# Four-layer graph network: vector work of the scores stage reordered, one affine step moved to ScalarE, output stores cut by batch

**Profiler page.** How to read it: one execution, slowest core, us unless ns; L and a number is a source line. 1 busy time by engine, 2 the same in 40 slices (tenths; PEclk the granted TensorE clock), 3 DMA queues, 4 the chain that set the end, 5 groups by cost and what they waited for, 6 DMA issues and landing times. The chain is left out here.

```text
span 2111.3 us, 36104 instructions
## 1 busy us (share of the span) xinstructions
PE 1760.1 (83%) x9135; PEld 1399.2 (66%) x9135; DVE 1665.4 (79%) x6975; ACT 1197.1 (57%) x2946; POOL 121.8 (6%) x343
## 2 busy tenths in 40 slices
PE   3689898988958874499869999996899889889884
PEld 2566676766633332377658888885779778878874
DVE  5899999999998987788886666663777888788773
ACT  1255555555436764277736666665666666666662
POOL 0001011101000000100021112100000000000000
PEclk7555555555559998699979999998999999999996
DMA  4200000000000000000001112112001110110111
GB/s 108 75 1 0 0 0 0 0 0 0 0 1 1 1 1 0 0 3 8 6 4 21 30 20 60 29 21 60 1 15 27 41 18 23 41 41 8 34 21 20
DMA packets 48509, 39.04 MB, mean 18 GB/s; under 512 B 6493, under 2 KB 42014, under 8 KB 48158
## 3 DMA queue, kind: packets, MB, share of 16 engines
q1 hardware_dynamic: 48414, 37.91, 8.5%
HBM read 20.59 MB, written 17.30 MB: 18 GB/s over the span
## 5 line engine op out<-in xcount | busy, mean ns | idle before, releaser
L1852 ACT ACTIVATE x<-ls_gates,ls_lbias 128x256 f32<-128x256 f32 (+2 forms) x624 | 304.1, 563 | 76.5 <-PE ls_gates L1814 48.5
L1781 PE MATMUL ls_gates<-ls_Xhi,ls_Wih_hi 128*128 128x256 f32 (+2 forms) x624 | 214.1, 355 | 55.4 <-DVE ls_Xhi L1951 45.5
L1781 PE MATMUL ls_gates<-ls_Xhi,ls_Wih_lo 128*128 128x256 f32 (+2 forms) x624 | 210.0, 348 | 0.0
L1781 PEld LDWEIGHTS ls_gates<-ls_Xhi,ls_Wih_hi 128*128 128x128 f32 x624 | 128.6, 206 | 68.5 <-DVE ls_Xhi L1951 49.8
L646 ACT ACTIVATE eig_mu<-eig_pS,tiny 128x1 f32<-128x1 f32 x126 | 33.0, 262 | 243.6 <-PE eig_pS L713 243.6
L1781 PE MATMUL ls_gates<-ls_Xlo,ls_Wih_hi 128*128 128x256 f32 (+2 forms) x624 | 141.9, 346 | 2.1 <-DVE ls_Xlo L1956 1.9
L1898 ACT ACTIVATE x<-x 128x512 f32<-128x512 f32 (+2 forms) x144 | 70.2, 487 | 126.0 <-DVEq L1937 126.0
L720 PE MATMUL eig_pP<-IAQ,eig_u 128*128 128x128 f32 x252 | 96.6, 485 | 45.8 <-DVE eig_u L497 43.8
L1781 PEld LDWEIGHTS ls_gates<-ls_Xhi,ls_Wih_lo 128*128 128x128 f32 x624 | 128.8, 206 | 7.9
L1575 ACT ACTIVATE g_lane<-g_B 128x512 f32<-128x512 f32 x128 | 76.4, 597 | 100.3 <-PE g_B L1656 45.5
L720 PEld LDWEIGHTS eig_pP<-IAQ,eig_u 128*128 128x128 f32 x252 | 60.6, 299 | 102.6 <-DVE eig_u L497 102.6
(11 more groups left out here) (491 smaller groups left out, 4860.0 us busy)
## 6 DMA issues: line engine op xcount, KB each, us to landing
rest<-x SPq DMA_DIRECT2D x128, 64.0 KB, 2.4
x<-rest SPq DMA_DIRECT2D x8, 1024.0 KB, 5.0
out<-x SPq DMA_DIRECT2D x256, 32.0 KB
scratch<-g_lane SPq DMA_DIRECT2D x64, 8.0 KB
x<-in_Wih SPq DMA_DIRECT2D x1, 1024.0 KB, 4.8
x<-in_Whh SPq DMA_DIRECT2D x1, 1024.0 KB, 6.8
L_W<-in_L_W SPq DMA_DIRECT2D x2, 128.0 KB
g_sm_s<-scratch SPq DMA_DIRECT2D x1, 256.0 KB, 2.8
```

The costliest lines, as they stand in the source:

```text
L1781: return nc.tensor.matmul(G[l][:, q, 0:n].rearrange("p (w b) -> p w b", b=LB), Wx[w][:, w0 + q * P:w0 + (q + 1) * P], view(X(i, l, part), ...
L1852: return nc.scalar.activation(g[l][GATE[q]][:, 0:n], G[l][:, GATE[q], 0:n], ACT.Tanh if q == "g" else ACT.Sigmoid, bias=bias[:, (skip - 1) ...
```

**Timings so far.**

| what | value |
|---|---|
| time, median of 3 runs (lowest to highest) | 2114.45 us (2109.65 to 2114.69) |
| time of the profiled execution | 2113.07 us |
| its span | 2111.3 us |
| TensorE matmul busy | 1760.1 us (83%) |
| VectorE busy | 1665.4 us (79%) |
| ScalarE busy | 1197.1 us (57%) |
| GpSimd busy | 121.8 us (6%) |
| stores `out<-x` | 256 of 32.0 KB |
| stores `scratch<-g_lane` | 64 of 8.0 KB |
| score stage, first query product to last edge product | 881.4 to 1056.1 us |

**Task.**

```python
def _L0_gnn_ref(features, A, ...):
    ...
    h = relu(_batchnorm(x @ W1.T + b1, g1, be1))
    out = h @ W2.T + b2
    return _batchnorm(out, g2, be2).reshape(b, n, -1)

def _L1_gnn_ref(H, W_lin, W_val, a, W_out, A0, src, dst):
    Xq, Xv = (H @ W_lin.T).reshape(bt, n, h, dh), (H @ W_val.T).reshape(bt, n, h, dh)
    e = einsum('behd,hd->beh', leaky_relu(Xq[:, src] + Xq[:, dst], 0.2), a) + log(A0[src, dst] + 1e-8)[None, :, None]
    e_t = e.transpose(1, 0, 2)
    ex = exp(e_t - segment_max(e_t, src)[src])
    attn = ex / segment_sum(ex, src)[src]
    Y = segment_sum(attn[..., None] * Xv[:, dst].transpose(1, 0, 2, 3), src)
    return Y.transpose(1, 0, 2, 3).reshape(bt, n, d) @ W_out.T

x = x + L0(relu(layernorm(x)), adj)
x = x + L1(relu(layernorm(x)), adj)      # x: 128 batches x 128 nodes x 128
x = x + L2(relu(layernorm(x)), adj)      # eigenvectors of adj
x = x + L3(relu(layernorm(x)), adj)      # two products, then LSTMs over windows
```

**Change tried.** In `scores`: `y` is done by VectorE for pair 0 alone and by ScalarE (behind the square root, ahead of the copy of `z`) for the others. On VectorE the copies of lane 1 of the query and value products move from ahead of the norm statistics to between the statistics and the scale. The score product `s` is written to the bank of `yT` and no longer to that of `hT`, with its waits changed to suit. Softmax groups 0 and 1 are shifted together one turn later, group 0 is weighed one turn later, and the shift of group 2 moves from the last turn of `scores` to the first of `layers`. In `lstms`, a lane's 16 stores of 8 partitions each become 8 stores, one for each batch, of 16 partitions each.

```diff
@@ scores, VectorE
-                if name == "y":
+                if name == "y" and isinstance(k, int) and k == 0:
@@
-                    if name == "qv":
+                    if name == f"qv {l}":
@@
-                if name == "softmax" and isinstance(k, int) and k >= PAIRS - 4:
+                if name == "softmax" and isinstance(k, int):
                     if k == PAIRS - 3:
+                        softmax_shift(nc, v, link, T, M, 0)
+                        softmax_shift(nc, v, link, T, M, 1)
+                    if k == PAIRS - 2:
                         softmax_weigh(nc, v, link, T, M, 0)
-                    else:
-                        softmax_shift(nc, v, link, T, M, {PAIRS - 4: 0, PAIRS - 2: 1, PAIRS - 1: 2}[k])
-
-            piped(v, 5, [(4, "z"), (1, "add"), (3, "qv"), (1, "statistics"), (1, "scale"), (4, "softmax"), (0, "y")], run, link, PAIR + NORM_STATISTICS + NORM_SCALE + PAIR)
+
+            piped(v, 5, [(4, "z"), (1, "add"), (3, "qv 0"), (1, "statistics"), (3, "qv 1"), (1, "scale"), (4, "softmax"), (0, "y")], run, link, PAIR + NORM_STATISTICS + NORM_SCALE + PAIR)
@@ scores, ScalarE
+                if name == "y" and not (isinstance(k, int) and k == 0):
+
+                    a.sem_inc(T["passed_a"], 1)
+                    for l in range(PAIR):
+                        nc.scalar.activation(y[l][:, :], big[:, bass.ds(of_pair(k, l), CH)], ACT.Identity, bias=T["bn2"][:, 1, 0:1],
+                                             scale=T["bn2"][:, 0, 0:1]).then_inc(S["y"], 1)
@@
-                    nc.scalar.activation(sc[:, :], first[PAIR - 1][:, 1, :], ACT.Copy).then_inc(S["sk"], 1)
+                    nc.scalar.activation(sc[:, :], first[PAIR - 1][:, 0, :], ACT.Copy).then_inc(S["sk"], 1)
@@
-                if name == "exp" and isinstance(k, int) and k >= PAIRS - 4 and k != PAIRS - 3:
-                    softmax_exp(nc, a, M, {PAIRS - 4: 0, PAIRS - 2: 1, PAIRS - 1: 2}[k])
-
-            piped(a, 5, [(2, "h 0"), (3, "qv 0"), (2, "h 1"), (3, "qv 1"), (4, "keep"), (4, "s"), (2, "hT"), (1, "root"), (3, "z"), (4, "exp")], run)
+                if name == "exp" and isinstance(k, int) and k == PAIRS - 3:
+                    softmax_exp(nc, a, M, 0)
+                    softmax_exp(nc, a, M, 1)
+
+            piped(a, 5, [(2, "h 0"), (3, "qv 0"), (2, "h 1"), (3, "qv 1"), (4, "keep"), (4, "s"), (2, "hT"), (1, "root"), (0, "y"), (3, "z"), (4, "exp")], run)
@@ scores, TensorE
                     if name == "yT":
+                        if l == PAIR - 1 and not (isinstance(k, int) and k < 4):
+
+                            p.wait_ge(S["sk"], k - 3)
@@
                     if name == "hT":
                         p.wait_ge(S["h"], mark(k, l))
-                        if l == PAIR - 1 and not (isinstance(k, int) and k < 2):
-
-                            p.wait_ge(S["sk"], k - 1)
@@
                 if name == "s":
                     p.wait_ge(S["leak"], mark(k, PAIR - 1))
+                    if not (isinstance(k, int) and k == PAIRS - 1):
+
+                        p.wait_ge(S["qd"], mark(k + 1, 0))
                     for l, j, row in rows:
-                        last = nc.tensor.matmul(first[PAIR - 1][row:row + Q32, 1, :], T["ahead"][:, :], zl[l][:, j * CH:(j + 1) * CH], start=True, stop=True)
+                        last = nc.tensor.matmul(first[PAIR - 1][row:row + Q32, 0, :], T["ahead"][:, :], zl[l][:, j * CH:(j + 1) * CH], start=True, stop=True)
@@ layers, VectorE, first turn
                         softmax_weigh(nc, v, link, T, M, 1)
+                        softmax_shift(nc, v, link, T, M, 2)
                         softmax_shift(nc, v, link, T, M, 3)
@@ layers, ScalarE, first turn
+                    softmax_exp(nc, a, M, 2)
                     softmax_exp(nc, a, M, 3)
@@ lstms, SyncE
-                    for t in range(NB):
-                        sp.dma_start(out[i * (LLANES * LB) + l * LB:i * (LLANES * LB) + (l + 1) * LB, t:P:NB, :],
-                                     xr[i % 2][t * LB:(t + 1) * LB, l * W:(l + 1) * W].rearrange("b (j d) -> b j d", d=P)).then_inc(stored, 16)
+                    for b in range(LB):
+                        sp.dma_start(out[i * (LLANES * LB) + l * LB + b, :, :].rearrange("(j t) d -> t j d", t=NB),
+                                     xr[i % 2][b:P:LB, l * W:(l + 1) * W].rearrange("t (j d) -> t j d", d=P)).then_inc(stored, 16)
```

More of the change, by code:

```diff
@@ L1402, in softmax_shift @@
         v.wait_ge(M["shifted"], g)
-        v.wait_ge(M["weighted"], max(g - 1, 1))
+    if g > 1:
+        v.wait_ge(M["weighted"], 2)
     link(nc.vector.tensor_tensor(s, s, T["logw"][:, :], ALU.add))
@@ L1413, in softmax_weigh @@
     v.wait_ge(M["exp"], g + 1)
+    v.wait_ge(M["shifted"], g // 2 * 2 + 2)
     if g:
-        v.wait_ge(M["shifted"], min(g + 2, GROUPS))
         v.wait_ge(M["weighted"], g)
@@ L1992, in _ @@
                     sp.wait_ge(res, part_of(i, 1, l))
-                    for t in range(NB):
-                        sp.dma_start(out[i * (LLANES * LB) + l * LB:i * (LLANES * LB) + (l + 1) * LB, t:P:NB, :],
-                                     xr[i % 2][t * LB:(t + 1) * LB, l * W:(l + 1) * W].rearrange("b (j d) -> b j d", d=P)).then_inc(stored, 16)
+                    for b in range(LB):
+                        sp.dma_start(out[i * (LLANES * LB) + l * LB + b, :, :].rearrange("(j t) d -> t j d", t=NB),
+                                     xr[i % 2][b:P:LB, l * W:(l + 1) * W].rearrange("t (j d) -> t j d", d=P)).then_inc(stored, 16)
                 if i + 2 < LTURNS:
-                    sp.wait_ge(stored, 16 * NB * LLANES * (i + 1))
+                    sp.wait_ge(stored, 16 * LB * LLANES * (i + 1))
                     load(i + 2)
-            sp.wait_ge(stored, 16 * NB * LLANES * LTURNS)
+            sp.wait_ge(stored, 16 * LB * LLANES * LTURNS)
 def build(nc, D, scratch, rest, out):
```

**After the run.** The kernel now needs 1.3% less time.

The kernel takes 2085.21 us (median) against 2113.18 us before: a ratio of 0.9867, with a 95% interval of 0.9850 to 0.9884.

A forecast was written before the change was run, and what follows sets the result against it. TensorE was taken to nearly bound the steady score turns, and one queue's store issues the end. Terms -6.5 - 2 + 2.6 - 11 = -17 us from 2114.45 gave 2098 us, range 2090 to 2107.

The forecast's parts named there:

- the account of the steady turn: Score stage: TensorE, idle 0.54 us of a 10.79 us turn, nearly bounds it; both gaps (0.25 and 0.29 us) should close.
- the twelve turns: Steady turns of the score stage: some 13 turns saving about 0.5 us each, 6.5 us in all.
- the fill: Three filling turns of the score stage: taking 1.0 us of y out of their chain saves perhaps 2 us.
- the drain: Last turns of the score stage, where its pipeline runs out: gives and takes about the same, forecast 0 us.
- the moved shift: First turn of the next pipeline: a softmax shift ahead of the residual add, for which the norm waits, costs 2.6 us.
- the end: Store queue at the kernel's end: 16 issues taking 10 to 12 us instead of 32 in 23.64 us; 11 us saved.
- y moves to ScalarE, which has room: Steady score turns: VectorE begins the leaky step only after 1.01 us of y; moving y closes TensorE's 0.25 us gap.
- this hold-up: ScalarE, score turns: y ahead of z's copy delays the leaky step some 0.5 us a turn; part of the slower case, 0.02.

**Why the prediction was too small.**

The change saves 28.0 us of 2113: 13.75 us in the score stage and 13.7 us in the stores at the end, less about 1.8 us for the softmax shift that moved. Direction and places were right, but 17 us were forecast. The step that failed is the account of the steady turn (1); the other terms were mis-sized (2 to 6). Against the forecast the twelve turns gave 1.8 us more, the fill 2.05, the drain 1.4, the moved shift 0.8 and the end 2.7.

1. *TensorE nearly bounds the turn, and closing its two gaps (0.25 and 0.29 us) pays.* This step failed. TensorE was busy for 10.27 of the 10.81 us of a turn:

```profile
961.54:972.35 10.81, 10.27 (x58) 7.83 (x57) 9.42 (x32) 8.21 (x19) 0.00 (x0) 1.00 0.01 3
```

Behind the stretch stand its length and TensorE's busy time. But the turn was closed by a loop: leaky step on VectorE, query products of both lanes on TensorE, copy of lane 1 on VectorE, statistics, root, scale, y, next leaky step, 10.80 us in all, with 0.71 us of it VectorE's wait for the product of lane 1 and 0.35 us its wait for the root. With the score product in another bank alone, which closed the gap of 0.29 us, the kernel took as long as before (ratio 1.0003, 0.9993 to 1.0012). With lane 1's copies moved behind the statistics alone, which takes the wait for the product out of the loop, the turn fell to 10.44 us and the kernel to 0.9964 of its time. The prediction does not count this reorder at all, and it is what opens the stage. The whole change without it, that is, with the two moves that the prediction does count, has a turn of 10.99 us, longer than the 10.79 us before, and gains no more than the stores alone bring (0.9945 of the time before, against 0.9932). So it was luck that the 6.5 us forecast for the turns came near the 8.3 us measured. With the reorder TensorE's own order is the limit, or nearly so (109.13 of 110 us busy), and then the bank pays: 10.15 us a turn against 10.57 with the score product put back in hT's bank alone. The Trainium skill, "Perfetto Trace Analysis", section "Identifying the Most-Contended Engine", says that the matmul busy share is not a good measure of how close TensorE is to its roofline. No run here measures that roofline; what these turns show is that a share of 95% (10.27 of 10.81) went with an engine whose closed gap was worth nothing.

2. *Closing both gaps gives 0.5 us a turn, 6.5 us in all.* The size was off: the turn lost 10.79 - 10.15 = 0.64 us, and twelve turns 8.3 us, since the first of them lost more (11.27 us at a granted clock of 0.94 before, 10.12 us at 1.00 after). The gap shown as 0.29 us cost 0.48 us. From the start of the hT transposes to the start of z it is 1.41 us with the gap and 0.93 without, because two runs of four transposes take 0.66 and 0.63 us, with 0.29 between them, where one run of eight takes 1.10:

```profile
975.88 0.66 PE L1311 MATMUL g_B<-IAQ,g_lane 128*128 128x128 f32 x4
976.83 0.63 PE L1311 MATMUL g_B<-IAQ,g_lane 128*128 128x128 f32 x4 [0.29 <-ACT g_lane L1283]
977.29 3.62 PE L1326 MATMUL g_B<-GT,g_lane 128*128 128x256 f32 x16
```

3. *y moves to ScalarE, which has room; that closes the 0.25 us and gives 2 us in the fill.* Wrong in the steady turns: with y put back on VectorE the turn is 10.02 us, and with y on ScalarE 10.15, because there it stands ahead of the copy of z, for which the leaky step then waits 0.99 us. The prediction named this hold-up as a way to be wrong and priced it at 0.5 us a turn; it cost 0.13. In the fill the move is right, but not by itself. The fill took 30.55 us before, 29.57 with all but the reorder, 29.47 with all but the move of y, and 26.50 with the whole change: it needs both, and the 4.05 us cannot be shared out between them.

4. *The drain gives and takes the same.* It became 1.4 us shorter, 36.22 us for 37.63. With the score product put back in hT's bank alone it took 37.57 us. The softmax groups were reordered there too (group 0 is shifted one turn later and group 1, other than the description of the change says, one turn earlier); no run shows that order alone.

5. *The softmax shift that moves into the next pipeline costs 2.6 us, since the residual add stands behind it.* The residual add came 2.74 us later, but part of that was given back. In the second turn VectorE had waited 0.71 us for TensorE's output ahead of that add, and no longer does; the second add follows the first after 17.9 us instead of 18.9. Before, then after:

```profile
1096.12 0.69 DVE L1497 TENSOR_TENSOR x<-x,g_B 128x512 f32<-128x512 f32 x1 [0.71 <-PE g_B L1631]
```

```profile
1084.12 1.28 DVE L1509 TENSOR_TENSOR x<-x,g_B 128x512 f32<-128x512 f32 x2
```

Over eight profiles, four of each, the next pipeline takes 406.9 us on average (405.5 to 408.1) with the shift in its old place and 408.7 us (408.3 to 409.0) in the new one: 1.8 us.

6. *16 stores at 0.6 to 0.75 us take 10 to 12 us; 11 us saved.* The price was right, 0.64 us and 10.21 us in all, but the subtraction was not: 23.64 - 10.21 is 13.4 us, and even 12 us would have left 11.6. (The row that gave the 0.60 us is that of the 64 KB stores to the tensor `rest`; the stores to `scratch` are others, of 8 KB.) The end of the kernel became 13.7 us shorter, and the stores alone bring 14.5 us (ratio 0.9932, 0.9915 to 0.9949).

With the measured sizes the sum is -13.75 (score stage) + 1.8 - 13.7 = -25.7 us, inside the interval of the measured saving (24.5 to 31.7 us). The difference of 2 to 3 us to the median is within the spread of the LSTM stage, which took 611 to 615.5 us whatever the stores.

**What to carry to other kernels.**

When every engine of a software pipeline looks nearly full, follow one round of the loop through the engines' orders (who lets whom start, back to the same step) before counting the gaps of the fullest engine: a gap pays only if it lies on that loop, and moving one copy behind work that does not need it can be worth more than moving work to an idle engine. An operation moved to an engine with room must still find a place in that engine's order where nobody waits behind it; in these turns y ahead of the copy of z cost 0.13 us a turn. And where a kernel ends on one queue's issues, the number of issues times their length is the end, so count them first.

**What the runs showed of the hardware.**

A store of 16 partitions by eight pieces of 512 B takes 600 ns (median) to issue, less than the 697 ns of a store of 8 partitions by eight such pieces, though it has twice the pieces. The old stores, by line (the new ones stand in the section on the result):

```profile
L1994 SPq DMA_DIRECT2D out<-x x256: 697/697/996, 1566.0 to 2108.5; - x128
```

The Trainium skill, "DMA: Bandwidth & Descriptors", section "Why a DMA increments its semaphore by 16 and not by 1", says that a copy runs on the largest number of DMA engines up to 16 that divides the slowest dimension of both sides, and that the issuing sequencer itself writes the part of the semaphore's 16 that the others would have given. By that rule the old stores, of 8 rows, would have run on 8 engines and the new ones, of 16, on 16; the issue times agree in direction, but no run here shows that this is the reason.

The affine step y takes longer on ScalarE than on VectorE, 808 ns (median, kernel after) against 544 ns (median, kernel before) for 128x512:

```profile
L1268 ACT ACTIVATE g_lane<-big,bn x30: 797/808/832, 870.2 to 1009.9; 128x512 f32 x22, 128x512 f32<-128x512 f32 x8
```

```profile
L1216 DVE TENSOR_SCALAR g_lane<-big,bn x32: 535/544/1561, 863.0 to 1023.5; 128x512 f32 x22, 128x512 f32<-128x512 f32 x10
```
